# A graph-and-expert layer kernel: the rest of the sorted key columns prepared inside the summing loop, the gates in two parts, a bf16 bias

### What is the reference?

```
h = layernorm(x) @ W.T + b;  v = leaky(a1[row] + a2[col])
out1[row] = sum over edges of softmax_row(v) * h[col];  x = x + out1
gate graph (131072 edges + loops): agg = attention sums of 16 values per node
scores = mean over heads of layernorm(agg) * gamma + beta
w = softmax of the top 2 of 4 scores, 0 for the others
x = x + sum over experts e of w[e] * (gelu(xn @ W1[e] + b1[e]) @ W2[e] + b2[e])
```

### What does the change do?

Preparing the other 1,536 key columns becomes a generator, `rest_units`, cut into single operations and placed ahead of the second graph's sort in the same list of units, so that it runs between the additions. The places of a chunk grow from five to seven, and each sort stage becomes two units of one operation where it was one of two. The second store of step blocks and the load of the second graph's edges move from chunk 2 to chunk 7. The gates are computed for tiles 0 to 49 and then for the rest, with fewer comparisons, and mixing begins at slot 172 where it began at 175. The late slots' bias matmul reads three bf16 parts of the bias in one pass, prepared on DVE once the weights are loaded.

```diff
-VALUES = (2, 2, 2, 1, 2, 1, 1)
+VALUES = (3, 4, 3, 3, 1, 2, 1, 1)
-SORT_AT = (3, 8, 13, 18, 23)
+SORT_AT = (2, 6, 10, 14, 18, 22, 26)
+REST_ASK, REST_UNITS = 35, 42
+REST_BY = REST_UNITS // POINTS + 1
-SQRT_AT = (SUMS_AT + 3) // 2
-TOP_AT = (SUMS_AT + 5) // 2
-GATES_BY = (SUMS_AT + 6) // 2
-MIX_FROM = GATES_BY + 1
+SQRT_AT = ((SUMS_AT + 1) // 2, (SUMS_AT + 4) // 2)
+TOP_AT = ((SUMS_AT + 2) // 2, (SUMS_AT + 6) // 2)
+MIX_FROM = (SUMS_AT + 3) // 2
+SCORED = (slice(0, 50), slice(50, TILES))
...
             for c in range(CHUNKS):
-                if c == 2:
+                if c == REST_BY:
                     store_blocks(1, EARLY // P, GNN.q // P)
...
                     link(dve.tensor_scalar(moving, cu, 31 - 21 - bit, 31, ALU.logical_shift_left, ALU.arith_shift_right))
+                    yield
                     link(dve.tensor_tensor(moving, cu, moving, ALU.bitwise_and))
+                    yield
                     link(dve.tensor_tensor(cu, cu, moving, ALU.bitwise_xor))
+                    yield
                     link(dve.tensor_tensor(cu[:, by:], cu[:, by:], moving[:, :-by], ALU.bitwise_or))
                     yield
...
-            for _ in spread_units(KR, rest_mask):
-                pass
...
+            def rest_units():
+
+                yield from spread_units(KR, rest_mask)
+                yield from index_units(KR[:, OVERLAP:], REST, PADDED, GI[:, EARLY:], GI[:, EARLY:], rest_scratch,
+                                       lambda ins: link(ins, ready))
+                yield
+                ask_for_steps()
+                yield from row_marks(KR[:, OVERLAP:], RV[:, EARLY:], rest_scratch)
+                step_maxima(slice(EARLY // P, GNN.q // P))
+                dve.engine_nop().then_inc(filled, 4)
+                for _ in range(REST_UNITS - REST_ASK - 4):
+                    yield
...
                     done.add(dve.tensor_tensor(olo, lo, hi, ALU.min))
-                    if width == W:
-                        yield
+                    yield
                     link(dve.tensor_tensor(ohi, lo, hi, ALU.max), tally)
...
-            units = gate_units()
+            def all_units():
+
+                yield from rest_units()
+                yield from gate_units()
+
+            units = all_units()
...
+            hi, mid, lo = b2_cut
+            link(dve.tensor_copy(b2_rest, b2_all[0:3].rearrange("p e d -> p (e d)")))
...
+            dve.tensor_tensor(b2_parts, mid, hi, ALU.add).then_inc(late_bias, 1)
...
             def gate_values():
...
+                first, second = gates_of(0), gates_of(1)
+                for i in range(2):
+                    take_sums(i)
                     yield
...
-                link(dve.memset(beaten, 0.0))
-                for i in range(EXPERTS):
-                    for j in range(i + 1, EXPERTS):
-                        link(dve.tensor_tensor(var, scores[:, :, i], scores[:, :, j], ALU.is_ge))
...
-            for keys, n in ((KE, EARLY // P), (KR[:, OVERLAP:], REST // P)):
+            def turn_steps(keys, n):
+
                 asked_for()
...
+                if unit == REST_ASK:
+                    turn_steps(KR[:, OVERLAP:], REST // P)
...
-                        ins = pe.matmul(ps[:, at + t * 256:at + (t + 1) * 256], ones_row[:, :], b2_all[0:1, n % 4, :],
+                        ins = pe.matmul(ps[:, at + t * 256:at + (t + 1) * 256], ones_bf[:, :], b2_parts[:, n % 4 * D:(n % 4 + 1) * D],
```

More of the change, by code:

```diff
@@ L159, in sort_asks @@
 def sort_asks():
-    at, n = [], 59
+    at, n = [], REST_UNITS + 69
     for m in range(7):
-        at += [n, n + 2 + m]
-        n += 14 + m
+        at += [n, n + 2 + 2 * m]
+        n += 23 + 2 * m
     return at + [n + 1, n + 15, n + 36]
@@ L186 @@
 MIX_LOADS_AT = (SUMS_AT + 1) // 2
-SQRT_AT = (SUMS_AT + 3) // 2
-TOP_AT = (SUMS_AT + 5) // 2
-GATES_BY = (SUMS_AT + 6) // 2
-MIX_FROM = GATES_BY + 1
-LATE = -(-MIX_FROM // EXPERTS)
+SQRT_AT = ((SUMS_AT + 1) // 2, (SUMS_AT + 4) // 2)
+TOP_AT = ((SUMS_AT + 2) // 2, (SUMS_AT + 6) // 2)
+MIX_FROM = (SUMS_AT + 3) // 2
+GATES_BY = (SUMS_AT + 7) // 2
+LATE = -(-(GATES_BY + 1) // EXPERTS)
+SCORED = (slice(0, 50), slice(50, TILES))
 def mixed_by(n):
@@ L348, in program @@
         fin_in = [sem(f"fin_in{s}") for s in range(MIX_RING)]
-        fin_ready = sem("fin_ready")
+        fin_ready, late_bias = sem("fin_ready"), sem("late_bias")
         off_made = sem("off_made")
@@ L432, in program @@
         gat_bias, gamma, beta = (WK[:, 16896 + HE * i:16896 + HE * (i + 1)] for i in range(3))
+        b2_parts = WK[0:3, 16944:17456].bitcast(BF16)
+        b2_rest = WK[0:3, 14336:15360]
+        b2_cut = [WK[0:3, 15360 + 512 * i:15872 + 512 * i].bitcast(BF16) for i in range(3)]
         mix_bufs = [R1[:, late:late + 2560], WK[:, 14336:14336 + 2560]]
@@ L591, in _ @@
                     sp.wait_ge(flags_taken, 1)
+                    sp.wait_ge(late_bias, 1)
                     for ap_, name in ((gat_bias, "b_gat"), (gamma, "ln_gamma"), (beta, "ln_beta")):
@@ L602, in _ @@
                 if n == GATES_BY:
-                    sp.wait_ge(top_ready, 1)
+                    sp.wait_ge(top_ready, 2)
                     for i, g_late in enumerate(range(LATE, GROUPS)):
@@ L627, in _ @@
             for c in range(CHUNKS):
-                if c == 2:
+                if c == REST_BY + 2:
                     pool.wait_ge(filled, 8)
@@ L829, in _ @@
                         gate_step(c, k)
[L830 to L835, removed]
+                for i, part in enumerate(SCORED):
+                    if n == SQRT_AT[i]:
+                        act.wait_ge(var_ready, i + 1)
+                        act.activation(mu[:, part], var[:, part], ACT.Sqrt, bias=eps[:, :]).then_inc(std_made, 1)
+                    if n == TOP_AT[i]:
+                        act.wait_ge(top_ready, i + 1)
+                        act.activation(gates[:, part], scores[:, part], ACT.Exp).then_inc(top_done, 1)
         @block.vector
@@ L1062, in _ @@
             ask_for_steps()
-            row_marks(KE, RV[:, 0:EARLY], early_scratch)
+            for _ in row_marks(KE, RV[:, 0:EARLY], early_scratch):
+                pass
             step_maxima(slice(0, EARLY // P))
@@ L1338, in _ @@
             dve.wait_ge(weights_in, 16 * 5)
+            hi, mid, lo = b2_cut
+            link(dve.tensor_copy(b2_rest, b2_all[0:3].rearrange("p e d -> p (e d)")))
+            for part in (hi, mid):
+                link(dve.tensor_copy(part, b2_rest))
+                link(dve.tensor_tensor(b2_rest, b2_rest, part, ALU.subtract))
+            link(dve.tensor_copy(lo, b2_rest))
+            for k, part in enumerate((hi, mid, lo)):
+                link(dve.tensor_scalar(part, part, bias_pick[:, k:k + 1], None, ALU.mult))
+            link(dve.tensor_tensor(mid, mid, lo, ALU.add))
+            dve.tensor_tensor(b2_parts, mid, hi, ALU.add).then_inc(late_bias, 1)
             def y_copy(n):
@@ L1449, in _, with take_sums @@
             flags_read.pass_by()
[L1451 to L1465, removed]
+            def take_sums(i):
+                n = 25 if i < 3 else TILES - 75
+                dve.wait_ge(sums_ready, i + 1)
+                bank = (psA, psB)[i % 2]
+                dve.tensor_copy(sums[:, 25 * i:25 * i + n, :].rearrange("p t c -> p (t c)"),
+                                ps[:, bank:bank + n * CH]).then_inc(sums_taken, 1)
@@ new lines, in gates_of, with per_score, per_tile @@
+            def gates_of(i):
+                part = SCORED[i]
+                n = part.stop - part.start
+                sums_, agg_, squares_, den_, scores_, gates_, beaten_ = (
+                    v[:, part, :] for v in (sums, agg, squares, den, scores, gates, beaten))
+                mu_, var_ = mu[:, part], var[:, part]
+                def per_score(v):
+                    return v.rearrange("p (o n) -> p o n", o=1).broadcast_to([P, n, HE])
+                def per_tile(width):
+                    return mu_.rearrange("p (t o) -> p t o", o=1).broadcast_to([P, n, width])
+                dve.wait_ge(sums_taken, 2 * i + 2)
+                link(dve.tensor_scalar(den_, sums_[:, :, HE:HE + 4], 1e-16, None, ALU.add))
+                link(dve.reciprocal(den_, den_))
@@ L1466, in gate_values @@
                 for hd in range(HEADS):
-                    link(dve.tensor_tensor(agg[:, :, hd * 4:hd * 4 + 4], sums[:, :, hd * 4:hd * 4 + 4],
-                                           den[:, :, hd:hd + 1].broadcast_to([P, TILES, 4]), ALU.mult))
+                    done.add(dve.tensor_tensor(agg_[:, :, hd * 4:hd * 4 + 4], sums_[:, :, hd * 4:hd * 4 + 4],
+                                               den_[:, :, hd:hd + 1].broadcast_to([P, n, 4]), ALU.mult))
+                dve.wait_ge(dve_done, done.n)
@@ L1469, in gate_values @@
                 yield
                 dve.wait_ge(gates_need, 48)
[L1471 to L1475, removed]
+                link(dve.tensor_tensor(agg_, agg_, per_score(gat_bias), ALU.add))
@@ L1476, in gate_values @@
```

(69 more changed lines are left out.)

### What does the profiler show before the change?

The page is one execution under the profiler, slowest core; times in us unless marked ns, Lnnn a source line. Parts: engine busy times, 40 slices in busy tenths (PEclk is TensorE's granted clock), DMA queues, the critical chain, the costliest instruction groups (busy, mean ns, idle before and its releaser), DMA issues.

```text
span 5041.6 us, 57682 instructions
## 1 busy us (share of the span) xinstructions
PE 3495.8 (69%) x13909; PEld 2424.2 (48%) x13909; DVE 3160.6 (63%) x7279; ACT 2521.9 (50%) x6782; POOL 3010.6 (60%) x3037
## 2 busy tenths in 40 slices
PE   0454256566666666666656667899999999999886
PEld 0233123233333333333333336777777777777765
DVE  8988966666666666666555558155555555555477
ACT  0222245565565565566656555346464646555321
POOL 0000377777777777777777760577777777777001
PEclk9877677878777777777777776799999999999898
DMA  3111243333333333333443445422222222222177
GB/s 119 60 59 62 51 107 105 103 100 102 103 102 102 102 103 101 96 99 101 106 105 106 106 131 203 138 50 48 49 65 48 46 48 46 48 46 48 38 262 289
DMA packets 270295, 478.85 MB, mean 95 GB/s; under 512 B 78363, under 2 KB 174054, under 8 KB 264348
## 3 DMA queue, kind: packets, MB, share of 16 engines
q0 software_dynamic: 128928, 271.00, 22.5%
q1 hardware_dynamic: 141052, 204.30, 11.8%
HBM read 363.43 MB, written 111.63 MB: 94 GB/s over the span
## 4 chain that ended last, share of the span: by engine, by line
DVE 28%; PE 26%; POOL 23%; issue 12%; DVEq 5%; ACT 3%; DMA 2%; SPq 0%; POOLq 0%
POOL MEM L651 22%; PE ps L1691 16%; DVE MEM L1269 6%; DVEq L1254 4%; DVE MEM L923 2%; DVE MEM L925 2%; PE ps L1758 2%; PE ps L1745 2%; ACT hot L754 2%; PE ps L1721 1%; DVE MEM L936 1%; DVE MEM L937 1%; DVE MEM L1097 1%; PE ps L1630 1%; DMA MEM<-h_table,MEM 1%
## 5 line engine op out<-in xcount | busy, mean ns | idle before, releaser
L638 POOL DMA_INDIRECT MEM<-h_table,MEM x1856 | 1837.9, 990 | 1139.3 <-DVE MEM L1032 555.4
L1691 PE MATMUL ps<-MEM,hot 128*128 128x257 f32 x3712 | 1379.7, 489 | 371.0 <-DVE MEM L1269 304.2
L651 POOL DMA_INDIRECT MEM<-gate_table,FI x1122 | 1131.3, 1008 | 529.0 <-issue 341.6
L1269 DVE SCALAR_TENSOR_TENSOR MEM<-MEM,FI,ps 128x257 f32 x1856 | 894.5, 482 | 725.7 <-PE ps L1691 448.1
L1691 PEld LDWEIGHTS ps<-MEM,hot 128*128 128x128 f32 x3712 | 733.5, 230 | 960.3 <-ACT hot L754 530.6
L733 ACT ACTIVATE hot<-iota_row,FI 128x128 f32<-128x128 f32 x1856 | 735.1, 396 | 384.4 <-PE ps L1691 360.2
L754 ACT ACTIVATE hot<-hot,FI 128x128 f32<-128x128 f32 x1856 | 889.1, 479 | 2.1
L1758 PE MATMUL ps<-MEM 128*128 128x256 f32 x3136 | 752.9, 394 | 19.4 <-ACT MEM L794 19.4
L1745 PE MATMUL ps<-MEM 128*128 128x256 f32 x3136 | 747.3, 393 | 22.0 <-DMA MEM<-xT_tiles 22.0
L1758 PEld LDWEIGHTS ps<-MEM 128*128 128x128 f32 x3136 | 601.8, 196 | 116.4 <-ACT MEM L794 20.2
L1745 PEld LDWEIGHTS ps<-MEM 128*128 128x128 f32 x3136 | 601.1, 196 | 117.3 <-DMA MEM<-in_b 22.1
(11 more groups left out here) (303 smaller groups left out, 3320.7 us busy)
## 6 DMA issues: line engine op xcount, KB each, us to landing
y_rows<-MEM SPq DMA_DIRECT2D x176, 256.0 KB, 2.1
MEM<-y_rows SPq DMA_DIRECT2D x44, 1024.0 KB, 6.3
MEM<-h_table,MEM POOLq DMA_INDIRECT x1856, 2.8
h_table<-MEM SPq DMA_DIRECT2D x196, 128.5 KB, 2.6
MEM<-gate_table,FI POOLq DMA_INDIRECT x1122
x_rows<-MEM SPq DMA_DIRECT2D x14, 896.0 KB, 6.6
xT_tiles<-MEM SPq DMA_DIRECT2D x14, 896.0 KB, 4.1
MEM<-xT_tiles SPq DMA_DIRECT2D x98, 128.0 KB
```

The costliest lines, as they stand in the source:

```text
L638: pool.indirect_dma_start(rings[c % 2][:, j, :], None, h_table, bass.IndirectOffsetOnAxis(ap=GI.bitcast(I32)[:, q:q + 1], axis=0)).then_in ...
L651: pool.indirect_dma_start(GR[:, c % GATE_RING, j, :], None, gate_table, bass.IndirectOffsetOnAxis(ap=FI.bitcast(I32)[:, q:q + 1], axis=0)) ...
L1269: dve.scalar_tensor_tensor(target, target, falls[:, p, j:j + 1], ps[:, at:at + ROW], ALU.mult, ALU.add).then_inc(added, 1)
L1691: pe.matmul(ps[:, at:at + ROW], hot[:, q % HOTS, :], rings[p][:, j, :], start=True, stop=True).then_inc(summed, 1)
```

### What were the times without the change?

| | |
|---|---|
| median of 3 runs | 5043.26 us (5043.12 to 5043.58) |
| profiled execution | 5043.34 us, span 5041.6 us |
| PE busy | 3495.8 us (69%) |
| DVE busy | 3160.6 us (63%) |
| ACT busy | 2521.9 us (50%) |
| POOL busy | 3010.6 us (60%) |
| first and last addition of the first graph's loop | 657.1 us and 3039.1 us |
| one addition (L1269, 128x257) | 482 ns |
| preparing the rest: L1000, L1001 and L1002 (7 each), L999 (7) | 1,893, 1,892, 1,873 and 1,058 ns each |
| POOL work, 600 to 640 us | 19 instructions, 34.52 us busy |
| one gather in the loop (L638) | 990 ns |
| six bf16 matmuls of 128 columns (L1809), near 4700 us | 0.53 us |
| gate values on DVE (L1460 to L1507) | 4772 to 4822 us |
| PE waits for ACT's GELU (L794) after 4800 us | 19.4 us |
| PE's bias matmuls of the late slots (L1762) | 80 records, 27.8 us |

### What was expected?

The prediction priced the first graph's loop by the additions on DVE. It took 20 us off there and 39 us at the end: 5043 - 20 - 39 = 4984 us, range 4955 to 5016.

### Faster or slower?

Run time went down by 0.92%.

The changed kernel takes 4998.48 us (median; 4994.39 to 5004.82) against 5043.42 for the one before: a ratio of 0.9908, 95% interval 0.9891 to 0.9926. That is 45 us less, inside the range of the prediction and 14 us short of its gain. The profiled execution has a span of 4995.3 us, 46.3 less than before.

The account below looks back on a forecast made before the run.

Parts of the forecast that it names:

- The bf16 bias: Late slots at the end: two 0.62 us pairs become 0.2 us in all, so 20 slots give 20 us.
- Mixing three slots sooner: End: two groups, not eight, left after the last slot, at 3.2 us each: 19 us of the 25.4 us block.
- The gates in two parts: End: PE's stalls for the gates, 19.4 us before, stay about equal; ScalarE waits four times, on shorter pieces.
- 33 us gained by starting sooner: Entry to the first graph's loop: first addition near 624 us instead of 657.1, 33 us gained.
- 9 us of a wait: Chunk 0: DVE's 9.7 us wait for the second graph's edges goes away, 9 us gained.
- 34 us spent by the moved operations and their transposes: First graph's loop: about 40 moved operations cost 5 us in each of six chunks, 30 lost, and 4 for transposes.
- 12 us returned by smaller pieces: First graph's loop: the second graph's units cost 50 us over 46 chunks; smaller pieces may return 12.
- 20 us net: Entry and first graph's loop: gains less losses there, 20 us faster.
- The strongest way to end slower: Loop: wide operations halve the gather rate, 60 us lost over six chunks; late slots return nothing: 5062 us; slower 0.04.
- what the prediction took as unchanged: Everything outside two stretches, the entry to the first graph's loop and the end: no change claimed.

### Why the time fell by 45 us and not by 59

**The main cause of the gain is the end: 35 of the 46 us of the span.** With only the end changed the kernel took 5008.84 us beside 5041.61 before, and from the fold of the second graph's sums to the end it took 263.2 us against 298.5. Three parts make this up.

- The bf16 bias. The prediction gave it 20 us: two pairs of 0.62 us in each of 20 late slots become 0.2 us in all. The slots went from 8.55 to 7.72 us, because the bf16 matmuls take 0.21 us each, not together; the prediction's own row (six of 128 columns in 0.53 us) already gives 0.35 for the two. With the f32 bias put back alone, the end grew by 15.7 us. The mixing on DVE did not get in the way, though in half of these slots it has only 0.4 to 0.5 us of idle time left.
- Mixing three slots sooner. The prediction gave it 19 us (six groups fewer, 3.2 us each, after the last slot). The last block of mixing on DVE was 64 operations, 25.4 us, and is 24, 9.6 us: 15.8 us, five groups fewer. From PE's last matmul to the end it was 39.5 us, and with the f32 bias put back but the rest as changed 23.6, which says the same. This part was not run alone.
- The gates in two parts. The prediction expected no gain from PE's stalls. With the f32 bias put back, PE still took 3.7 us less from the fold to its last matmul than before (255.3 us against 259.0), and PE's waits for ScalarE's GELU fell from 19.4 us to 12.7. The waits are no price, though: other kernels with this end waited some 15 us and took the same 263.3 us.

The mechanisms of the first two held; the three sizes together were 39 predicted, 35 measured.

**In the first graph the prediction had the wrong engine as the bound.** It priced the loop by the additions on DVE: 33 us gained by starting sooner, 9 us of a wait, 34 us spent by the moved operations and their transposes, 12 us returned by smaller pieces, 20 us net. The start was right (30.7 us sooner), and the loop even gained 14.6 us, near the 20. That nearness is luck: every term had another worth, since the loop ends when POOL's gathers end. They begin at 579 us in both kernels, long before the loop, and run back to back. By the starts of the last gather, the 14.6 us are 24.3 gained by the places and smaller pieces, 10.9 lost by the move, and 1.2 between two kernels that are alike in the first graph (3000.6 and 2999.4). Two lines of the trace before say so and were not read: the gathers' 990 ns of busy time each and, between them, 583.9 us of idle time after the first, put down to "issue" and to PE, of which 566 are 0.305 us after each gather. Together they give 36.3 us for a chunk of 29. The prediction took a chunk near 31 us with the moved work and 26 without, both below what POOL allows, and the 36.4 us that it read for a chunk without the second graph's units is POOL's pace. One gather of 29 left out, with every matmul and addition kept, took the kernel from 4998 to 4958 us and the last gather from 2986.0 to 2951.1.

**So starting the additions 31 us sooner bought nothing, and moving the work into the loop cost 11 us.** With the rest of the key columns prepared ahead of the loop again, and the seven places kept, the kernel took 4979 us, 19 less than the change as made (20.1 in the spans). The gathers' earlier end (2975.1 against 2986.0) is 10.9 us of that, and 11.2 are a passage between the graphs that ran at a higher granted clock, which this study does not explain; 2.0 came back later. With five places the move cost the same, 10.7 us. The way in which it costs is in the rows: a wide operation of DVE lengthens the gather beside it. In the changed kernel, POOL and then DVE:

```profile
631.43 2.40 POOL L645 DMA_INDIRECT MEM<-h_table,MEM  x1 [0.30 <-issue]
...
634.14 0.95 POOL L645 DMA_INDIRECT MEM<-h_table,MEM  x1 [0.30 <-issue]
```

```profile
631.13 1.89 DVE L1009 TENSOR_TENSOR MEM<-MEM 128x1664 int32<-128x1664 int32 x1
```

The 1.89 us operation begins at 631.13 and ends at 633.02; the gather that starts in it takes 2.40 us instead of 0.95 and ends 0.8 us after it. In the kernel before, ahead of the loop, the same operations follow one another, again POOL and then DVE:

```profile
603.27 1.96 POOL L638 DMA_INDIRECT MEM<-h_table,MEM  x1 [0.30 <-issue]
605.54 2.32 POOL L638 DMA_INDIRECT MEM<-h_table,MEM  x1 [0.30 <-issue]
608.17 1.62 POOL L638 DMA_INDIRECT MEM<-h_table,MEM  x1 [0.30 <-issue]
```

```profile
605.15 1.89 DVE L1000 TENSOR_TENSOR MEM<-MEM 128x1664 int32<-128x1664 int32 x1
607.08 1.89 DVE L1001 TENSOR_TENSOR MEM<-MEM 128x1664 int32<-128x1664 int32 x1
```

There operations of 1.0 to 1.9 us with hardly a gap slow 19 gathers in 40 us, by some 16 us in sum; spread out, the 1.89 us operations catch a gather each. Summed over the first seven chunks, the gathers were lengthened by 25.8 us with the rest prepared ahead of the loop and the seven places kept, and by 34.9 us with it inside. The strongest way to end slower that the prediction named, wide operations that slow the gathers, was thus at work, but it cost 11 us and not 60, because most of that lengthening is paid ahead of the loop as well; and the late slots did return their time. (The terms given there make 5061 us, not 5062.) The Trainium skill, "SBUF — State Buffer", section "Who interferes with whom", says that VectorE and GpSimd share a pair of ports under an exclusive lock, and that a VectorE instruction with two SBUF inputs contends with a GpSimd instruction that reads SBUF. The trace agrees: this operation has two SBUF inputs, the gather reads its indices from SBUF, and it takes 2.40 us instead of 0.95. The same section reports that `tensor_tensor` did not stall transfers issued by GpSimd in a probe; for these indirect gathers the measurement differs, and decides.

**The 12 us for smaller pieces were the term most undersized: with the seven places, 24 us.** With five places and paired stages put back alone, the last gather started 24.1 us later and the kernel took 5016 us instead of 4998. With the rest ahead of the loop they are worth as much, 24.3 us. The prediction looked for the effect in DVE's share of a chunk. It lies in the gathers: 1858.9 us busy with pairs, 1831.3 with single operations, so 27.6 us more, less 3.0 us of shorter idle time and 0.6 us of an earlier start. In the trace with pairs, 88 gathers beside the 94 pairs of the 512-wide stages are lengthened by over 0.1 us, by 26.2 us in sum; with single operations 68 gathers beside the 188 operations, by 18.1 us; for the 1024-wide stages 19.4 and 6.4 us. Together that is 21 us. So two operations back to back hold up the gathers more than two apart; why is not shown, and the number of places was not changed by itself.

**The other misses are small.** The passage between the graphs took 2.6 us more and the second graph 1.0 us more. In sum: 59 predicted, 46.3 measured in the spans; 5.4 us of the difference lie in the loop, 3.7 in the end, 3.6 in what the prediction took as unchanged.

### What carries over to other kernels?

An engine whose page says 60% can be full: look at the stage's own rows, count the issue gap after each instruction as work (0.946 + 0.305 us here), and compare the first and last start of the stream with what count times pace gives. If a stream starts before a loop and ends with it, the loop's start is worth nothing, and what lengthens an element of the stream costs nearly its full price (24.1 us of 27.6 here). Shortening the stream pays less once another bound lies close below: 62 gathers fewer, 78 us, gave 34.9. And before moving side work under such a loop, look at what that work does to its neighbours, not only at whether its own engine has room.

### What was not expected of the hardware?

- An indirect gather of 128 rows of 1,028 bytes holds POOL for 0.946 us and is followed by 0.305 us in which nothing is shown; these are the medians in all seven kernels.
- A DVE operation on 128x1664 int32 with both inputs in SBUF (1.89 us) lengthened the gather that met it to 2.40 us. The seven operations of 1.02 us with one such input lengthened a gather each too, by 0.30 to 0.69 us.
- The passage between the graphs, the same program in each kernel, took 180 to 191 us: 180 to 183 where PE's granted clock was 0.67 to 0.73 in the second 30 us after the loop, 188 to 191 where it was 0.50 to 0.56.
- An f32 bias matmul of one row and 256 columns costs 0.62 us of PE (two records), one of three bf16 rows 0.21 us.
